# Zero products on TensorE at three more places and in two longer runs

### What is the reference?

```python
# layer 0: conditioned norm, attention of 16 heads of 8, projection, conditioned norm
h1 = attention(sln(hidden, w)) @ Wp.T + bp + hidden
x = sln(h1, w) + h1
# layer 1: two low-rank products with factors of the condition (rank 8)
y = einsum('btr,bdr->btd', einsum('btd,bdr->btr', x, a1), bb1)
y = gelu(y, approximate=False)
x = einsum('btr,bdr->btd', einsum('btd,bdr->btr', y, a2), bb2) + x
# layer 2: modulated rmsnorm, attention of 16 heads of 8, gated projection, gated MLP
q, k, v = heads(modulate(rmsnorm(x), scale_msa, shift_msa) @ Wqkv.T + bqkv)
x = x + gate_msa * (softmax(rmsnorm(q) * 8 ** -0.5 @ rmsnorm(k).T) @ v @ Wproj.T + bproj)
x = x + gate_mlp * (gelu(modulate(rmsnorm(x)) @ Wfc1.T + bfc1) @ Wfc2.T + bfc2)
# layer 3: norm, attention of 16 heads of 64, eight experts that pick 128 tokens each
q, k, v = heads((ln(x) + shift) @ Wqkv.T)
...
```

### What does the change do?

Zero products are added at three places on TensorE (ahead of scores 8, of scores 10 and of the first queries of layer 3), and two runs of them that were there are lengthened (ahead of y2 of the second half, from 9 to 10, and ahead of scores 12, from 8 to 13). That is 26 products more. Nothing else is touched.

```diff
             tail0(1, 2)
             pe.wait_ge(sem("normed"), 7)
-            keep_busy(9, 6)
+            keep_busy(10, 6)
             tail0(1, 3)
+            keep_busy(8, 6)
             scores(8)
             tail0(1, 4)
             scores(9)
             tail0(1, 5)
             tail0(1, 6)
+            keep_busy(5, 6)
             scores(10)
             weighted_values(8)
             scores(11)
...
             keep_busy(7, 6)
             tail2(0, 1)
             pe.wait_ge(sem("normed"), 11)
-            keep_busy(8, 6)
+            keep_busy(13, 6)
             scores(12)
...
             weighted_values(13)
             weighted_values(14)
+            keep_busy(7, 3)
             queries(0)
             keys(0)
             weighted_values(15)
```

### What does the profiler show before the change?

How to read it: one execution, slowest core, us unless ns; L and a number is a source line. 1 busy time by engine, 2 the same in 40 slices (tenths; PEclk the granted TensorE clock), 3 DMA queues, 4 the chain that set the end, 5 groups by cost and what they waited for, 6 DMA issues and landing times.

```text
span 290.3 us, 7715 instructions
## 1 busy us (share of the span) xinstructions
PE 251.6 (87%) x3294; PEld 141.9 (49%) x3304; DVE 219.5 (76%) x436; ACT 169.2 (58%) x279; POOL 66.5 (23%) x76
## 2 busy tenths in 40 slices
PE   8986898986798787899999999999999985869991
PEld 3432643332243233454735657575675741338991
DVE  0698889949678478987479788878888887779933
ACT  1696375597567754788667858577573465004510
POOL 8077330009201720000000000000008010066730
PEclk9999999999579999999999999999999999999998
DMA  7998000000000000000016000000000020001255
GB/s 253 437 425 295 7 3 0 3 0 2 0 2 0 2 0 3 0 2 2 2 32 269 3 11 2 14 0 13 11 3 12 11 82 3 1 23 34 37 101 145
DMA packets 9954, 16.31 MB, mean 56 GB/s; under 512 B 1344, under 2 KB 8512, under 8 KB 9280
## 3 DMA queue, kind: packets, MB, share of 16 engines
q1 hardware_dynamic: 8256, 14.36, 13.4%
q0 software_dynamic: 976, 0.85, 1.8%
q10 hardware_dynamic: 688, 0.60, 0.7%
HBM read 13.39 MB, written 2.42 MB: 54 GB/s over the span
## 4 chain that ended last, share of the span: by engine, by line
PE 49%; DVE 26%; ACT 10%; DMA 6%; issue 6%; POOL 1%; SPq 1%; POOLq 0%; DVEq 0%; ACTq 0%
PE PS L713 5%; PE PS L660 5%; PE PS L648 4%; PE PS L633 4%; PE PS L687 3%; PE PS L669 3%; PE PS L703 3%; DMA out<-WK,IDX 3%; PE PS L585 3%; DMA W<-in_w 2%; DVE PTB L1722 2%; DVE AR L1757 2%; PE PS L578 2%; PE PS L418 2%; DVE EX L1369 1%
## 5 line engine op out<-in xcount | busy, mean ns | idle before, releaser
L341 POOL TENSOR_TENSOR AR<-WK,CO 128x1024 f32<-128x1024 f32 x16 | 32.0, 2015 | 46.7 <-DVE WK L1430 25.6
L418 PE MATMUL PS<-IDLE 128*128 128x512 bf16 x138 | 36.3, 394 | 2.2 <-POOL EPSC L320 1.3
L368 POOL MEMSET AR<- 128x8 bf16 x8 | 1.0, 124 | 115.4 <-ACT AR L1113 115.4
L1113 ACT ACTIVATE AR<-PS,V 128x512 f32<-128x512 f32 x32 | 22.7, 770 | 3.9 <-PE PS L669 3.9
L1480 DVE TENSOR_TENSOR AR<-PS,ST 128x1024 f32<-128x1024 f32 x16 | 19.4, 1222 | 6.3 <-ACT ST L978 6.3
L418 PEld LDWEIGHTS PS<-IDLE 128*128 128x128 bf16 x148 | 13.4, 100 | 15.5 <-issue 4.3
L669 PE MATMUL PS<-CO,AR 128*128 128x128 f32 x128 | 17.1, 277 | 0.9 <-DVE AR L1480 0.9
L486 PE MATMUL PS<-AR,QT 64*32 64x256 f32 x256 | 11.5, 417 | 7.1 <-DVE EX L1369 5.2
L660 PE MATMUL PS<-W3S,WK 128*128 128x512 f32 x32 | 17.3, 628 | 0.0
L669 PEld LDWEIGHTS PS<-CO,AR 128*128 128x128 f32 x128 | 14.1, 141 | 6.7 <-DVE AR L1480 6.3
L713 PE MATMUL PS<-OA,W3S 128*128 128x128 f32 x128 | 16.2, 279 | 1.2 <-issue 1.2
(11 more groups left out here) (300 smaller groups left out, 581.8 us busy)
## 6 DMA issues: line engine op xcount, KB each, us to landing
W3S<-in_w SPq DMA_DIRECT2D x1, 2180.0 KB, 17.5
W<-in_w SPq DMA_DIRECT2D x1, 2048.0 KB, 10.4
FC<-in_wm SPq DMA_DIRECT2D x1, 2048.0 KB, 18.8
W<-in_wm SPq DMA_DIRECT2D x1, 2048.0 KB, 7.8
W<-in_w SPq DMA_DIRECT2D x1, 1152.0 KB, 8.8
XA<-in_xT SPq DMA_DIRECT2D x2, 256.0 KB, 4.0
B<-in_b2s SPq DMA_DIRECT2D x1, 512.0 KB, 18.3
odd_sum<-IDLE SPq DMA_DIRECT2D x4, 128.0 KB, 17.5
```

Of the source, the lines that this page charges most:

```text
L341: nc.gpsimd.tensor_tensor(KBD[:, n % 2, :, :], SQ[:, c:c + P].unsqueeze(1).broadcast_to([P, HR, P]), hmask.unsqueeze(2).broadcast_to([P, H ...
L418: mm(bank(b_), IDLE[:, 0:P], IDLE[:, :], start=True, stop=True)
L1113: A(QK3[:, t % 2, s, 4 * k:4 * k + 4, :].rearrange("p c n -> p (c n)"), bank((k3_bank(t) if s else q3_bank(t)) + k), ACT.Identity, bias=vc ...
```

### What were the times without the change?

| | us |
|---|---|
| median of 3 runs | 291.48 |
| lowest, highest | 290.04, 291.55 |
| profiled execution, own time | 292.07 |
| span of its trace | 290.3 |
| TensorE products busy | 251.6 (87%) |
| VectorE busy | 219.5 (76%) |
| ScalarE busy | 169.2 (58%) |
| GpSimd busy | 66.5 (23%) |
| mean granted TensorE clock | 0.979 |

### What happened to the run time?

Run time went up by 0.97%.

| | before | after |
|---|---|---|
| median, us | 291.48 (19 executions) | 292.27 (19 executions) |
| lowest, highest, us | 287.03, 295.28 | 291.13, 298.14 |
| ratio to before | | 1.0097 (95% interval 1.006 to 1.0133) |
| span of the profiled execution, us | 290.3 | 289.9 |
| its own time, us | 292.07 | 291.75 |

By this ratio the kernel is slower by about 1%; the medians differ by 0.3%. The ratio is not the quotient of the medians, since it leaves out slow runs, those more than 1.5% above the fastest of the same kernel. At a full clock the change costs some 3 us.

A forecast was written before the change was run, and what follows sets the result against it. Around the change TensorE was taken to wait on VectorE and ScalarE, with one stretch at half clock. From a summed gain of 0.5 to 2.2 us it took 1.2 us, forecasting 290.3 us, range 288.8 to 291.9 us.

The forecast's parts named there:

- those ahead of scores 12 and of layer 3's first queries: Five products take 1.1 us of a 1.53 us wait, seven take 1.5 us of 1.75 us; claimed to be free.
- the five products ahead of scores 10: Zero products on the path ahead of scores 10, claimed to give back 1.1 us of the gain.
- the clock would hold past 73 us: With the hole ahead of scores 9 largely filled, TensorE's clock should not halve there; later falls expected in about half the executions.
- 0.5 to 2.2 us: Gain from 0.5 us at scores 10 up to 2.2 us if the clock also holds over the next queries and keys.
- 1.0 and 0.4 us gained less 1.1 us given back: Mean of squares gains 1.0 us, scores 10 gains 0.4 us, five products return 1.1 us; VectorE sees scores 10 0.5 us earlier.
- The eight ahead of scores 8: They move scores 8 by about 1.4 us, but its VectorE reader begins only at 70.03 us; claimed loss: nothing.
- The rival that was named: Clock falls anyway; five products ahead of scores 10 take 2.1 us at half clock, giving 293.6 us; chance of slower 0.10.

### Why was the prediction wrong?

**The main cause: a wait for code that the prediction had no term for.** It gave 290.3 us, with 288.8 to 291.9 us as the range, and 292.27 us were measured. It priced the added zero products by the waits that they lie in, and called those ahead of scores 12 and of layer 3's first queries free. As work they are: the queries of layer 3 follow the step ahead of them at the same distance, 4.17 us (108.71 to 112.88 us before, 106.03 to 110.20 us after). As instructions they are not. The 26 products are 52 instructions, and they shift every later instruction of TensorE against the blocks of 256 in which its code is loaded. In the kernel after, a block ends after 116 of the 128 products in the scores of layer 3's third tile, the code behind it comes only at 155.11 us, and TensorE stands there for 2.05 us; its lead over the kernel before falls from 2.69 to 0.45 us at that one place. With 26 nearly workless products added to the kernel before, and nothing else, the wait came at the same product, of 2.22 us, and the kernel took 1.0128 times as long (1.0038 to 1.0217). With 15 such products added to the kernel after, the code for these scores came at 143.85 us and the wait was gone; at a mean clock of 0.994 or more the kernel took 288.7 to 290.5 us instead of 291.1 to 292.3 us, and the ratio to before fell from 1.0097 to 1.0026 (the intervals, 1.006 to 1.0133 and 0.9972 to 1.0081, overlap a little). The wait and the 0.87 us of the five products ahead of scores 10 (below) are together 2.9 us, about what the change costs at a full clock.

**The clock, right in the trace.** The prediction said that the clock would hold past 73 us, and that 0.5 to 2.2 us would come of it. It held (granted clock 1.00 in 70 to 78 us; before, it was 0.50 from 74 us on), the mean of squares took 1.12 instead of 2.08 us, and the gain up to the first queries of layer 3 was 1.66 us. One sum on the way was off: 1.0 and 0.4 us gained less 1.1 us given back are 0.3 us at the end of scores 10, not 0.5 us. The traces have this 0.3 us (from the start of the mean of squares to the end of scores 10 it is 3.12 us before and 2.80 us after), and 0.5 us with what was gained ahead of it. The sum was then read from one execution of the kernel before in which the clock had fallen, although the profile's mean clock of 0.979 gave no word on how often it does. Of 36 executions of before, 8 had a mean clock of 0.994 or more and took 287.7 to 288.7 us: in these hardly any fall of the clock was there to be won back. And the change doesn't keep the clock up in all executions: 11 of its 19 were below 0.994. Where it fell in them was not traced; it may have been behind the wait for code.

**The five products ahead of scores 10, right in direction.** They were said to give back 1.1 us of the gain; with five small ones in their place the next queries came 0.87 us earlier behind the mean of squares (4.91 against 5.78 us).

**The eight ahead of scores 8 cost nothing, as said.** Their reader on VectorE begins 1.01 us earlier, and the work ahead of the change 1.02 us.

**The rival that was named was the wrong one.** It let the clock fall all the same and put the loss on the five products at half clock, 293.6 us. The loss came 47 us behind the first queries of layer 3, among products that wait for nothing of what was added.

**Why the code came late there is open in part.** The 128 products of these scores, with their weight loads, are 256 instructions in 1.29 us, so a block lasts only a few us here. In the kernel before with 26 small products, with blocks counted in 256s from the wait, the load of code came 4.0 us after TensorE entered the block ahead; for 20 of the 26 loads of this execution it was 1.4 us at most. In after the 2 MB load of the experts' weights held 98% of the DMA engines from 151 to 155 us, and the load of code came at 155.11 us. With the 2 MB load started later it came at 150.00 us, and the wait was gone. A wait can also come without a late load: with 30 small products added to the kernel after, a load of code came 0.9 us after TensorE had entered the block ahead, but that block was used up in 2.4 us, and 1.20 us of wait followed. That the 2 MB load lengthens the wait is supported by these times, but not shown: in one execution with the later load, and five small products in place of the five zero products, the load of code came at 154.73 us with no other transfer on the way, and 1.28 us of wait stood there all the same. Why is open. What slowed the executions of 293 to 294 us with the later load was not seen, as they were not traced.

### What carries over to other kernels?

An instruction added to an engine that streams its code has two prices: the time in its place, and the shift of every later instruction against the blocks in which code is loaded. After any such edit, look in the timeline for waits put down to "issue" inside a run of equal instructions, and in the DMA view for the code load that ends them; some nearly workless instructions elsewhere tell this price from the first. One profiled execution shows what a clock fall costs, not how often it happens.

### What did the runs show of the hardware?

A wait for code can be paid again by the clock: behind the 2.22 us of the kernel before with 26 small products the granted clock was 0.57 over 160 to 164 us, and the keys took 3.01 instead of 1.98 us. It need not be: behind the 2.05 us of after the clock stayed at 1.00, and the keys took 1.98 us. A wait of the same kind was in the kernel before already (its timeline, 0 to 56 us), in the weighted values of layer 0's third tile, while the first weights were loading; in the profiled execution of after it did not occur, and after was 1.02 us ahead when the change began:

```profile
28.04 0.27 PE L501 MATMUL PS<-AR,PT 128*32 128x36 f32 x8 [0.67 <-DVE PT L1376]
29.70 0.40 PE L501 MATMUL PS<-AR,PT 128*32 128x36 f32 x24 [1.39 <-issue]
```

Up to there the instructions of both kernels are the same. The wait stood in both traced executions without the change (1.39 us, and 1.52 us with the 26 small products) and in none of the six with all or most of it, where a load of code came at 24 to 26 us instead of 27 to 28 us. Whether this is chance or comes of the change stays open; so the 1.02 us are not counted as its gain.
